# Graph attention kernel: destination rows in six tensors, and the four block numbers of a group read as the bytes of one word

### What is the reference?

```python
def _gatv2(x, src, dst, Wl, bl, Wr, br, att, bias):
    n = x.shape[0]
    h, c = att.shape
    xl = (x @ Wl + bl).reshape(n, h, c)
    xr = (x @ Wr + br).reshape(n, h, c)
    e = jax.nn.leaky_relu(xl[src] + xr[dst], 0.2)
    s = jnp.einsum('ehc,hc->eh', e, att)
    m = jax.ops.segment_max(s, dst, num_segments=n)
    a = jnp.exp(s - m[dst])
    alpha = a / jax.ops.segment_sum(a, dst, num_segments=n)[dst]
    out = jax.ops.segment_sum(alpha[:, :, None] * xl[src], dst, num_segments=n)
    return out.reshape(n, h * c) + bias
...
h = lrelu(_gatv2(x, src, dst, l0_Wl, l0_bl, l0_Wr, l0_br, l0_att, l0_bias))
h = lrelu(_gatv2(h, src, dst, l1_Wl, l1_bl, l1_Wr, l1_br, l1_att, l1_bias))
h = lrelu(_gatv2(h, src, dst, l2_Wl, l2_bl, l2_Wr, l2_br, l2_att, l2_bias))
h = lrelu(_gatv2(h, src, dst, l3_Wl, l3_bl, l3_Wr, l3_br, l3_att, l3_bias)) + x
...
x = _layernorm(x + normalized_h, axis=-1)
```

### What does the change do?

`xr_parts` becomes six tensors, one for each of the three bf16 parts and each half of 128 features, so that a block starts at the same distance from the start of each of them. All writers (the copies of ScalarE, the subtractions of VectorE and GpSimd) work half by half, so that in layers 0 to 2 each of these instructions of 256 columns becomes two of 128. A new tensor `block_bytes` holds the block numbers as bytes; a DMA fills it once, at the start. TensorE loads one 32-bit word of it per group, in place of four words of `block_row`, and takes four block numbers from it with shifts and masks. VectorE goes on with `block_row`. To make room `pads` moves into `weighted`.

```diff
--- before.py
+++ after.py
@@ -21,6 +21,7 @@
 F32 = mybir.dt.float32
 BF16 = mybir.dt.bfloat16
 I32 = mybir.dt.int32
+U8 = mybir.dt.uint8
 ALU = mybir.AluOpType
 ACT = mybir.ActivationFunctionType
 AX = mybir.AxisListType
@@ -114,7 +115,7 @@
 
         ring = sb("ring", [P, 2 * CT * WROW])
         acc = sb("acc", [P, NB, WSUM])
-        xr_parts = sb("xr_parts", [P, PARTS, NB, FMAX], BF16)
+        xr_parts = [[sb(f"xr_part{r}_{q}", [P, NB, P], BF16) for q in range(FMAX // P)] for r in range(PARTS)]
         s_self = sb("s_self", [P, NB, HMAX])
         ident = sb("ident", [P, P])
         iota_row = sb("iota_row", [P, P])
@@ -122,11 +123,11 @@
         tile_no = sb("tile_no", [P, TG])
         block_edge = sb("block_edge", [P, NB - 1])
         ones = sb("ones", [P, P])
-        pads = sb("pads", [1, 2, NPAD], I32)
         fpad = sb("fpad", [1, P])
         loc_e = sb("loc_e", [P, TG * P])
         src_e = sb("src_e", [P, TG * P], I32)
         block_row = sb("block_row", [1, NT + 1], I32)
+        block_bytes = sb("block_bytes", [1, NT], U8)
         pen_f = sb("pen_f", [P, NC, P], BF16)
         pen_b = sb("pen_b", [P, NC, P], BF16)
         chunk_cont = sb("chunk_cont", [1, NC])
@@ -181,6 +182,7 @@
         spare = ring[:, 2 * AREA:]
         weights = spare[:, 0:4 * FMAX].rearrange("p (k f) -> p k f", k=2)
         small = spare[:, 4 * FMAX:4 * FMAX + 8 * NB * HMAX].rearrange("p (k n) -> p k n", k=8)
+        pads = weighted[0:1, 0, :, :].rearrange("o t f -> o (t f)")[:, 0:2 * NPAD].bitcast(I32).rearrange("o (k e) -> o k e", k=2)
         tmp = relu_z[:, :, :, :, :].rearrange("p a t k e -> p (a t k e)").rearrange("p (k f) -> p k f", f=FMAX)
 
 
@@ -288,6 +290,10 @@
 
             return x_place[:, b, :] if l == 0 else area(0, WR[l - 1])[:, b, k * P:k * P + KP[l]]
 
+        def halves(n):
+
+            return [(q, q * P, min((q + 1) * P, n)) for q in range(ceil_div(n, P))]
+
         def rest_of(b, n):
 
             return tmp[:, 2 + b % 6, 0:n]
@@ -363,6 +369,15 @@
                 skip_runtime_bounds_check_because="a count of block ends not after the tile, of NB - 1 in all")
             return v
 
+        def blocks_of_group(eng, l, c, g):
+
+            _, v = nc.values_load_multi_w_load_instructions(
+                block_bytes.bitcast(I32)[0:1, bass.ds(local(l, c, NG, g), 1)], engines={eng.engine}, min_val=0,
+                max_val=(NB - 1) * 0x01010101,
+                skip_runtime_bounds_check_because="four counts of block ends, one per byte, of NB - 1 in all")
+            return [(v[0] >> 24 if k == GT - 1 else (v[0] >> 8 * k) & 255 if k else v[0] & 255)
+                    .with_bounds(min_val=0, max_val=NB - 1) for k in range(GT)]
+
         def y_root(q):
 
             return tiny[:, 6:7] if q == 0 else small[:, 4, 0:NB]
@@ -416,6 +431,8 @@
                 sp.wait_ge(stored, (5 + TG) * 16)
                 sp.wait_ge(prep_taken, 1)
                 sp.dma_start(block_row[:, 1:NT + 1], blk_d[0:NT].rearrange("(o t) -> o t", o=1)).then_inc(keys_in, 16)
+                sp.dma_start(block_bytes[:, :].rearrange("o (t q) -> o t q", q=1),
+                             blk_d[0:NT].bitcast(U8).rearrange("(o t q) -> o t q", o=1, q=4)[:, :, 0:1]).then_inc(keys_in, 16)
 
                 for j, s in enumerate((0, -1, 1)):
                     view = key_d[P + s:P + s + NT * P].rearrange("(c t e) -> t c e", t=CT, e=P)
@@ -584,8 +601,10 @@
 
                 fs = FS[l]
                 pool.wait_ge(second, l * NB + b + 1)
-                pool.tensor_tensor(xr_parts[:, 2, b, 0:fs], rest_of(b, fs), xr_parts[:, 1, b, 0:fs],
-                                   ALU.subtract).then_inc(third, 1)
+                for q, f0, f1 in halves(fs):
+                    ins = pool.tensor_tensor(xr_parts[2][q][:, b, 0:f1 - f0], rest_of(b, fs)[:, f0:f1],
+                                             xr_parts[1][q][:, b, 0:f1 - f0], ALU.subtract)
+                ins.then_inc(third, 1)
 
             def merge(l, q):
 
@@ -713,10 +732,15 @@
                     if b >= 1 and b <= NB:
                         act.wait_ge(projected, l * NB + b)
                         act.activation(area(0, WR[l])[:, b - 1, 0:FS[l]], bank(b - 1)[:, 0:FS[l]], ACT.Copy)
-                        act.activation(xr_parts[:, 0, b - 1, 0:FS[l]], bank(b - 1)[:, FS[l]:2 * FS[l]], ACT.Copy).then_inc(parted, 1)
+                        for q, f0, f1 in halves(FS[l]):
+                            ins = act.activation(xr_parts[0][q][:, b - 1, 0:f1 - f0],
+                                                 bank(b - 1)[:, FS[l] + f0:FS[l] + f1], ACT.Copy)
+                        ins.then_inc(parted, 1)
                     if b >= 2:
                         act.wait_ge(rest_ready, l * NB + b - 1)
-                        act.activation(xr_parts[:, 1, b - 2, 0:FS[l]], rest_of(b - 2, FS[l]), ACT.Copy).then_inc(second, 1)
+                        for q, f0, f1 in halves(FS[l]):
+                            ins = act.activation(xr_parts[1][q][:, b - 2, 0:f1 - f0], rest_of(b - 2, FS[l])[:, f0:f1], ACT.Copy)
+                        ins.then_inc(second, 1)
                 if l == 0:
                     pen_copies()
                 edge_phase(act, l, run_chunk(l))
@@ -763,7 +787,7 @@
                     pe.wait_ge(oht_ready, lin(c, NG // 2, g // 2 + 1))
                 for q in range(nk):
                     for r in range(PARTS):
-                        ins = pe.matmul(zk[q], xr_parts[:, r, bass.ds(blk, 1), q * P:(q + 1) * P].rearrange("p b f -> p (b f)"),
+                        ins = pe.matmul(zk[q], xr_parts[r][q][:, bass.ds(blk, 1), :].rearrange("p b f -> p (b f)"),
                                         oht[:, g // 2 % 2, (g % 2 * GT + k) * P:(g % 2 * GT + k + 1) * P],
                                         start=False, stop=(r == PARTS - 1 and q == nk - 1))
                 if k % ut == ut - 1:
@@ -819,7 +843,7 @@
                     for g, _, sums, _ in plan:
                         scores_of = (c, g - 1) if g > 0 and scores else (shift(c, -1), NG - 1) if g == 0 and soft else None
                         if scores:
-                            blks = blocks_of(pe, l, c, g * GT, GT)
+                            blks = blocks_of_group(pe, l, c, g)
                         for k in range(GT):
                             if scores:
                                 z_tile(l, c, g, k, blks[k])
@@ -960,7 +984,7 @@
                 dve.sem_inc(taken, 1)
             dve.sem_inc(prep_taken, 1)
 
-            dve.wait_ge(keys_in, 16 * (1 + 3 + 2))
+            dve.wait_ge(keys_in, 16 * (2 + 3 + 2))
             here, before, after = (k[0:CT] for k in key_t)
             link(dve.tensor_tensor(pen_f[0:CT, :, :], here, before, ALU.not_equal))
             link(dve.tensor_tensor(pen_b[0:CT, :, ::-1], here, after, ALU.not_equal))
@@ -995,7 +1019,8 @@
                     merge(l - 1, 1)
                 tab = area(0, WR[l])
                 if FP[l] > fs:
-                    dve.memset(xr_parts[:, :, :, fs:FP[l]], 0.0)
+                    for r in range(PARTS):
+                        dve.memset(xr_parts[r][0][:, :, fs:FP[l]], 0.0)
                 dve.wait_ge(att_ready, l + 1)
 
                 def heads(v):
@@ -1015,7 +1040,10 @@
                     dve.wait_ge(parted, l * NB + b + 1)
                     if b >= 6:
                         dve.wait_ge(third, l * NB + b - 5)
-                    dve.tensor_tensor(rest_of(b, fs), xr, xr_parts[:, 0, b, 0:fs], ALU.subtract).then_inc(rest_ready, 1)
+                    for q, f0, f1 in halves(fs):
+                        ins = dve.tensor_tensor(rest_of(b, fs)[:, f0:f1], xr[:, f0:f1], xr_parts[0][q][:, b, 0:f1 - f0],
+                                                ALU.subtract)
+                    ins.then_inc(rest_ready, 1)
                     if FP[l] > fs:
                         dve.memset(tab[:, b, fs:WR[l]], 0.0)
                     dve.tensor_tensor(acc[:, b, 0:fs], tab[:, b, 0:fs], xr, ALU.add).then_inc(z_kept, 1)
```

### Where does the old version spend its time?

The page is one execution under the profiler, slowest core; times in us unless marked ns, Lnnn a source line. Parts: engine busy times, 40 slices in busy tenths (PEclk is TensorE's granted clock), DMA queues, the critical chain, the costliest instruction groups (busy, mean ns, idle before and its releaser), DMA issues.

```text
span 5144.2 us, 134395 instructions
## 1 busy us (share of the span) xinstructions
PE 4542.2 (88%) x43507; PEld 3500.9 (68%) x43507; DVE 3527.5 (69%) x8385; ACT 1347.6 (26%) x4274; POOL 3498.6 (68%) x3708
## 2 busy tenths in 40 slices
PE   0799999999879999999987999999997687878874
PEld 0277777777547787777744777777774566666663
DVE  5357777777766777777775777777777355554556
ACT  0323333333232333333323333333332111212110
POOL 1577777777577777777757777777764777777771
PEclk9999999999889999999988999999997678777685
DMA  1244444444324444444423444444441333333331
GB/s 38 60 130 128 126 126 125 126 125 126 83 82 132 126 126 125 126 126 126 125 61 104 130 126 124 126 125 126 125 125 43 81 80 82 82 82 81 80 82 36
DMA packets 255131, 538.77 MB, mean 105 GB/s; under 512 B 76622, under 2 KB 107556, under 8 KB 254466
## 3 DMA queue, kind: packets, MB, share of 16 engines
q0 software_dynamic: 146880, 389.63, 29.9%
q1 hardware_dynamic: 107618, 140.55, 10.1%
HBM read 516.78 MB, written 13.98 MB: 103 GB/s over the span
## 4 chain that ended last, share of the span: by engine, by line
PE 76%; DMA 8%; POOL 7%; DVE 5%; issue 4%; SPq 0%; ACT 0%; DVEq 0%; POOLq 0%; ACTq 0%
PE ps_o L814 28%; PE ps_z L766 19%; PE ps_z L760 14%; PE ps_s L780 7%; DMA ring<-table,src_e 7%; POOL ring L542 6%; PE ps_o L863 1%; PE ps_m L794 1%; PE ps_s L784 1%; DVE acc L1163 1%; PE ps_s L863 1%; PE ps_m L863 1%; PE ps_z L851 1%; DVE ring L909 0%; PE ps_m L796 0%
## 5 line engine op out<-in xcount | busy, mean ns | idle before, releaser
L542 POOL DMA_INDIRECT ring<-table,src_e x3328 | 3197.0, 961 | 1189.5 <-issue 627.9
L814 PE MATMUL ps_o<-weighted,oh 128*128 128x264 f32 (+1 forms) x6656 | 2106.1, 403 | 41.2 <-DVE acc L1163 38.2
L1163 DVE TENSOR_TENSOR acc<-acc,ps_o 128x264 f32 (+1 forms) x3328 | 1242.1, 373 | 1179.2 <-PE ps_o L814 1125.2
L766 PE MATMUL ps_z<-oht,xr_parts 128*128 128x128 bf16 x17472 | 1717.4, 227 | 1.0
L638 ACT ACTIVATE relu_z<-ps_z 128x512 f32<-128x512 f32 x1456 | 867.2, 596 | 2831.1 <-PE ps_z L766 2808.8
L760 PE MATMUL ps_z<-ident,ring 128*128 128x128 f32 x5824 | 1307.6, 295 | 307.4 <-DMA ring<-table,src_e 300.9
L766 PEld LDWEIGHTS ps_z<-oht,xr_parts 128*128 x17472 | 1406.5, 102 | 121.7 <-issue 4.4
L760 PEld LDWEIGHTS ps_z<-ident,ring 128*128 128x128 f32 x5824 | 806.3, 152 | 694.9 <-DMA ring<-table,src_e 332.8
L814 PEld LDWEIGHTS ps_o<-weighted,oh 128*128 128x128 f32 x6656 | 1106.3, 209 | 118.7 <-DVE acc L1163 91.8
L1146 DVE TENSOR_TENSOR weighted<-ring,ps_p 128x1024 f32<-128x1024 f32 (+1 forms) x784 | 793.6, 1012 | 0.0
L1136 DVE TENSOR_TENSOR oh<-ps_p,loc_e 128x512 f32<-128x512 f32 x832 | 567.6, 682 | 42.7 <-ACT max_e L658 36.2
(11 more groups left out here) (229 smaller groups left out, 2346.4 us busy)
## 6 DMA issues: line engine op xcount, KB each, us to landing
locbc<-loc_rows SPq DMA_DIRECT2D x417, 256.0 KB
ring<-table,src_e POOLq DMA_INDIRECT x3328
ring<-table SPq DMA_DIRECT2D x3, 3250.0 KB, 13.2
table<-ring SPq DMA_DIRECT2D x36, 260.0 KB, 2.5
ring<-table SPq DMA_DIRECT2D x1, 1650.0 KB, 7.9
table<-ring SPq DMA_DIRECT2D x12, 132.0 KB, 2.0
acc<-in_x SPq DMA_DIRECT2D x2, 768.0 KB
ring<-key_rows SPq DMA_DIRECT2D x3, 416.0 KB
```

The costliest lines, as they stand in the source:

```text
L542: pool.indirect_dma_start(rows(l, x2, t, 1)[:, 0, :], None, table[l][:, :], bass.IndirectOffsetOnAxis(ap=src_e[:, local(l, c, CT, t):local ...
L766: ins = pe.matmul(zk[q], xr_parts[:, r, bass.ds(blk, 1), q * P:(q + 1) * P].rearrange("p b f -> p (b f)"), oht[:, g // 2 % 2, (g % 2 * GT ...
L814: pe.matmul(ps_o[:, k % 2, 0:WS[l]], oh[:, g % 2, k, :], weighted[:, g % 2, k, 0:WS[l]], start=True, stop=True).then_inc(summed, 1)
L1163: dve.tensor_tensor(a, a, ps_o[:, t % 2, 0:WS[l]], ALU.add).then_inc(flushed, 1)
```

### How fast was the old version?

| | before |
|---|---|
| time, median of 3 runs | 5142.2 us (5138.04 to 5142.42) |
| the profiled execution's own time | 5145.95 us |
| its span in the profile | 5144.2 us |
| TensorE (PE) busy | 4542.2 us, 88% |
| TensorE weight loads (PEld) busy | 3500.9 us, 68% |
| VectorE (DVE) busy | 3527.5 us, 69% |
| GpSimd (POOL) busy | 3498.6 us, 68% |
| ScalarE (ACT) busy | 1347.6 us, 26% |
| mean granted clock of TensorE | 0.917 |

### What did the forecast say?

The prediction took TensorE to bound layers 0 to 2, its sequencer too little ahead to cover the block-number load, and the gathers to bound layer 3. 5142 - 125 (loss won back) + 8 (copies) = 5025 us, between 4955 and 5130 us.

### Faster or slower?

Change in run time: -2.4%.

| | before | after |
|---|---|---|
| time, median of 8 runs each | 5143.91 us (5138.04 to 5146.07) | 5018.3 us (5015.87 to 5021.09) |
| ratio | | 0.9757, 95% interval 0.9746 to 0.9767 |
| span of the profiled execution | 5144.2 us | 5021.8 us |
| mean granted clock of TensorE | 0.917 | 0.908 |

The kernel became 2.4% faster. The chain of waits of the kernel after, 700 to 712 us, answers to the earlier trace rows: start us, us, what, matmuls in the piece. These lines run from the end of one group into the next; the load of the block numbers stands ahead of the first tile after 707.98.

The account below looks back on a forecast made before the run.

Parts of the forecast that it names:

- the loss: Edge phases of layers 0 to 2, first tile behind the block-number load: about 0.2 us a group, 624 groups, 125 us, mostly won back.
- the load: TensorE's load of the block numbers in every group: it would stay near 1.0 us.
- the register operations: Ahead of the xr matmuls: 20 of 24 a group would go, saving 0.9 us of sequencer time a group.
- the prediction's way: TensorE's sequencer, freed of most address operations, catches up faster behind an unchanged load; most of 125 us is won.
- The rival that the prediction named: One register operation stays per matmul, unpacking (0.3 us a group) is added behind the load: about 5270 us; chance of slower 0.14.
- Shifts and masks: Unpacking of block numbers on TensorE's sequencer: about six operations added, 0.3 us a group.
- the pace of the gathers: Layers 0 to 2: a group can't go below 5.03 us from 5.37 us, at most 210 us gain in all.
- layer 3: Its edge phase wins nothing: gathers come one per 1.26 us and TensorE waits for them.
- The smaller copies of the node phases: Node phases get more and smaller copies, put at 8 us of cost.

### Why the prediction had the time right and the mechanism partly wrong

The prediction was 5025 us, a gain of 125 us less 8 us, and the kernel took 5018.3 us. It had the loss right (about 0.2 us in each group of layers 0 to 2, in the tile behind the load of the block numbers) and its sum took that loss as won back. Two of the steps that were to win it back were wrong, the load and the register operations. That the time came out so near is in part luck: the change also removed the long load, which the prediction had put down as unchanged, and that alone gives nearly the same gain.

**The main cause of the gain is the shorter load.** In the kernels before and after, TensorE's load of the block numbers takes 1001 ns for four words and 301 ns for one. With that part of the change alone (one word of four bytes, its shifts and masks, xr still in one tensor) the kernel took 5022.1 us against 5142.1 us, nearly all of the gain. With everything of the change in place but four words loaded, of which one was used, it took 5173.7 us, so that the 700 ns of the load by themselves were worth 155 us there. The prediction said the load would stay near 1.0 us. That step failed: here the price goes with the number of words, 300 ns for one, 533 ns for two, 1001 ns for four.

**The register operations did not go.** The prediction said that 20 of the 24 address operations of a group would vanish, as six matmuls would share an address. Each xr matmul kept one: per tile one fused operation of 46 ns and five plain ones of 32 ns, in place of six fused ones. What shrank was the distance from the start of one to the start of the next, from 124 to 112 ns. The prediction had priced these operations by their recorded 46 ns, 1.1 us a group; at 124 ns each, 24 of them take the sequencer about 3.0 us. Still, this part is worth something by itself: the six tensors alone, with the load of four words, took 5070.4 us, 72 us less than before. So what is left of the prediction's way, less time for the same number of register operations behind a load that stays long, gave a little over half of the 125 us. The rival that the prediction named (the operations stay, the unpacking is added, 5270 us) had its condition met, but the shorter load more than paid for the unpacking.

**Shifts and masks** were put at six operations and 0.3 us a group. They are five, but each takes the sequencer some 97 ns, about 0.5 us. What they cost depends on the load: with four words loaded and one used, the kernel took 103 us more than with the six tensors alone, whose load is as long and which has no unpacking, 91 us of it in the edge phases of layers 0 to 2; with one word loaded the edge phases are within 1.5 us of those of a kernel without it.

**Why two parts worth 120 and 72 us make 125 together.** With TensorE's sequencer hardly loaded (one block number for all four tiles of a group, the other three left out) the edge phases of layers 0 to 2 took 1071 us each. The kernel after takes 1072 us, the one with the word alone 1074 us, the one with the six tensors alone 1092 us, the kernel before 1116 us. So the array's own pace is the floor, 1071 / 208 = 5.15 us a group, and the word alone reaches it but for 3 us a layer. The prediction bounded the gain by the pace of the gathers, 5.03 us a group; the array's bound comes first. The loss it read from the trace, about 0.2 us in each of 624 groups, was right: (1116.3 - 1071.9) / 208 = 0.21 us.

**Where the load hurts.** Neither the longest piece of sequencer work nor its sum sets the loss. The load cut in two of 533 ns, one ahead of the first tile and one ahead of the third, made the kernel slower, 5246.6 us against 5142.3 us, and cut in four it took 5273.9 us. What counts is the lead: how far TensorE's sequencer is ahead of the array when the load comes. The sequencer holds at the score matmuls until they start, with no register operation and no load for about 1.0 us before, so that its lead begins anew in each group. From there it has 0.57 us of scores and two tiles of 1.06 us in the array to build a lead before the load ahead of the next group.

In the kernel before that lead was used up by 1.0 us of load: in about six of ten groups the transposes behind the load start within 60 ns of its end. In the kernel after next to none do, and about 0.52 us lie between them in the median. Behind the load of before, the array waits for six steps of 124 ns, where it could go at 56 ns. The weight loads of that tile's xr matmuls, from the start of the first to the start of the last, stretch from 332 to 509 ns on average (in 400-1250 us). With the six tensors alone it is 384 ns, with the word alone 336 ns, in the kernel after 334 ns. In the kernel before the other three tiles of a group stay at 332 ns. A load put right behind the scores meets a lead of 0.57 us at most, and there a load of 0.53 us stretches the tile to 615 ns, while the first tile of the group is still at 445 ns.

This also explains why equal savings of sequencer time gave 72 and 120 us: the one shortens the work ahead of and behind the load, but leaves 1.0 us of it in one piece; the other takes 0.7 us from that piece, and the unpacking is spread over the tiles. This reading of the two gains is an argument from the traces; no run moved the unpacking. What holds the sequencer at the scores stays open. It is not the relu of ScalarE that they wait for: that had ended 2.3 us before them in the median.

**What else was forecast.** As forecast, layer 3 did not change (1047.4 and 1046.6 us), as its gathers come one per 1.26 us before and after. The smaller copies of the node phases cost 5 us by the two profiles where 8 us were put down. Not foreseen were 7.3 us at the start: the DMA of the byte list (832 elements of one byte) stands ahead of the larger loads, and the first xr matmul moved from 235.0 to 242.3 us; without the list it was back at 234.9 us.

### What carries over to other kernels?

When an engine is busy all the time and yet some of its pieces are longer than their like, look at the sequencer's own instructions ahead of the long piece: here a load of four words into registers, 1.0 us, in front of work that has a register operation for each matmul. Pack what the registers need in fewer words. Keep a load away from the place right behind an instruction at which the sequencer holds; that the best place is where the array has the most work queued follows from the same account, but no run moved the one load. Splitting the load cost 104 us in two parts and 132 us in four. Parts of a change that each win alone may share one floor, so measure the floor with the cost left out.

### What did the runs show of the hardware?

- A load into registers from SBUF on TensorE took 300, 533 and 1001 ns for one, two and four words. On VectorE the loads of up to four numbers, nearly all of them of four, from the same list took 342 ns in the median, so that VectorE's sequencer did not pay this price by the word. The Trainium skill, "DMA: Bandwidth & Descriptors", section "Latency and other measured facts", gives a `tensor_load` a floor of about 600 ns; the traces here have 295 ns on TensorE and 316 ns on VectorE, and the measurement decides.
- Register operations recorded with 32 and 46 ns stood 112 and 124 ns apart when each had one matmul behind it, and about 97 ns apart with none between them. The recorded length is the smaller part of the price.
- TensorE's sequencer ran no register operation and no load for about 1.0 us ahead of the score matmuls and went on 30 ns behind the start of the first of their weight loads, though the relu that they wait for had ended 2.3 us earlier in the median. The Trainium skill, "Perfetto Trace Analysis", section "Tensor Engine Instruction (MATMUL, LD_WEIGHTS)", has the sequencer push an instruction to a wait queue and turn to the next before its semaphores are satisfied. In the kernel after, the sequencer does run ahead at the xr matmuls (a register operation 0.54 us ahead of its weight load in the median). At the scores it does not, and as their relu was done, it is not that wait that stops it.
